# A sparse layer's first product: three tiles of tokens for four, and gates in six slots for eight

## The edit

The dense tokens are cut into three tiles of 406, 406 and 404 columns. The seven picks of gates of a pair now stand behind six tiles: picks 0 and 1 behind the first tile, 6 behind the sixth. `after` stays as it was and is still what VectorE's `body` walks through, with `low_part` of the next pair's second half behind `largest` of pick 6.

```diff
-    tiles = 4
-    width = tokens // tiles
+    tiles = 3
+    wide = -(-tokens // (2 * tiles)) * 2
+    edges = [min(n * wide, tokens) for n in range(tiles + 1)]
...
     after = ((0,), (1,), (2,), (3,), (4,), (5,), (6,), ())
+    in_tiles = ((0, 1), (2,), (3,), (4,), (5,), (6,))
+    in_second = ((2, 3), (4,), (5, 6))
...
-                        pe.matmul(acc[:, t, :width], w[p][:, a, c, :],
-                                  x1t[:, b, c, t * width:(t + 1) * width],
+                        pe.matmul(acc[:, t, :edges[t + 1] - edges[t]], w[p][:, a, c, :],
+                                  x1t[:, b, c, edges[t]:edges[t + 1]],
...
-                            gates(0, 0, t + 2)
+                            for k in ((2,), (3,), (4, 5))[t]:
+                                gates(0, 0, k)
...
                         if late:
-                            for k in ((2, 3), (4,), (5, 6), ())[t]:
+                            for k in in_second[t]:
                                 gates(1, 1, k)
                         elif more:
-                            for k in after[4 * p + t]:
+                            for k in in_tiles[tiles * p + t]:
                                 gates(i + 1, 1 - m, k)
```

More of the change, by code:

```diff
@@ L1777, in hidden_layer @@
         for t in range(tiles):
-            lo, hi = max(at, t * width), min(at + n, (t + 1) * width)
+            lo, hi = max(at, edges[t]), min(at + n, edges[t + 1])
             if lo < hi:
-                parts[t].append((k, n, lo - at, hi - at, lo - t * width, hi - t * width))
+                parts[t].append((k, n, lo - at, hi - at, lo - edges[t], hi - edges[t]))
     turned = sem("w1_turned")
@@ L1974, in evacuate @@
                     act.wait_ge(stored[p], 16 * (i + 1))
-                act.activation(h[p][:, t * width:(t + 1) * width], acc[:, t, :width], ACT.Relu).then_inc(h_out, 1)
+                act.activation(h[p][:, edges[t]:edges[t + 1]], acc[:, t, :edges[t + 1] - edges[t]],
+                               ACT.Relu).then_inc(h_out, 1)
             def signs(i, m, k):
```

## What the kernel has to compute

```python
inter = xf @ c1_w.T @ c2_w.T                     # 1600 x 3584, rank 16
blk = inter.reshape(B * T, n_blocks, SPARSITY)   # 56 groups of 64
idx = jnp.argmax(blk, axis=-1) + jnp.arange(0, INTER, SPARSITY)
w1_g = w1[idx]
w2_g = w2t[idx]
h = jax.nn.relu(jnp.einsum('bkm,bm->bk', w1_g, xf))
out = jnp.einsum('bk,bkm->bm', h, w2_g)
```

## Where the time went without the edit

| what | value |
|---|---|
| median of three runs | 3398.78 us |
| the profiled execution, its own time | 3397.29 us |
| its span | 3395.5 us |
| granted TensorE clock, mean share of the full one | 0.987 |
| busy over the span: TensorE, VectorE, ScalarE, GpSimd | 97%, 72%, 48%, 32% |
| first to last `sums` matmul | 2502.6 to 2992.9 us |
| stretch 2705 to 2740 us (35 us) of it: TensorE, VectorE, ScalarE, GpSimd busy | 34.33, 32.95, 23.36, 17.47 us |
| stretch 2740 to 2775 us (35 us): the same | 34.57, 32.87, 22.79, 18.32 us |

### One profiled run, no edit

How to read it: one execution, slowest core, us unless ns; L and a number is a source line. 1 busy time by engine, 2 the same in 40 slices (tenths; PEclk the granted TensorE clock), 3 DMA queues, 4 the chain that set the end, 5 groups by cost and what they waited for, 6 DMA issues and landing times. The chain is left out here.

```text
span 3395.5 us, 51461 instructions
## 1 busy us (share of the span) xinstructions
PE 3284.4 (97%) x17962; PEld 2931.7 (86%) x17962; DVE 2448.4 (72%) x4043; ACT 1626.8 (48%) x3371; POOL 1092.3 (32%) x1273
## 2 busy tenths in 40 slices
PE   8999999899999899999999999999979999999998
PEld 7888888799999899999999877877769999977877
DVE  6555567767866577777777776767748998977876
ACT  5333344334433477777777634423266666621120
POOL 0000000000000277777777411112013444546554
PEclk9999999999999999999999999999989999999999
DMA  4333333465444443344435366677436877899888
GB/s 146 101 106 105 100 99 98 112 187 136 111 119 125 116 115 111 94 114 115 112 95 140 100 164 165 148 176 161 164 126 220 297 279 285 283 326 347 290 273 310
DMA packets 427093, 566.44 MB, mean 167 GB/s; under 512 B 168724, under 2 KB 291092, under 8 KB 426740
## 3 DMA queue, kind: packets, MB, share of 16 engines
q1 hardware_dynamic: 365972, 357.89, 34.8%
q0 software_dynamic: 59824, 203.58, 19.6%
q10 hardware_dynamic: 1072, 2.10, 0.2%
HBM read 430.64 MB, written 139.40 MB: 168 GB/s over the span
## 5 line engine op out<-in xcount | busy, mean ns | idle before, releaser
L2498 PE MATMUL wo_bank<-wo_w,wo_l 128*128 128x512 f32 (+1 forms) x2124 | 484.6, 390 | 7.7 <-ACT wo_s L2589 6.7
L322 PE MATMUL kv_bank<-kv_wo,operands 128*128 128x512 f32 x2016 | 477.9, 393 | 2.5 <-ACT kv_scratch L434 2.5
L2498 PEld LDWEIGHTS wo_bank<-wo_w,wo_l 128*128 128x128 f32 (+1 forms) x2124 | 389.2, 183 | 102.9 <-issue 8.5
L844 PE MATMUL pr_bank<-pr_xo,operands 128*128 128x400 f32 x2304 | 433.8, 348 | 19.8 <-DVE pr_u L971 10.1
L322 PEld LDWEIGHTS kv_bank<-kv_wo,operands 128*128 128x128 f32 x2016 | 375.7, 188 | 79.2 <-issue 2.9
L844 PEld LDWEIGHTS pr_bank<-pr_xo,operands 128*128 128x128 f32 x2304 | 423.9, 190 | 22.7 <-issue 12.9
L1915 PE MATMUL hid_acc<-x1t,hid_w 128*128 128x304 f32 x2688 | 402.2, 306 | 11.7 <-DVE hid_w L2031 11.7
L1915 PEld LDWEIGHTS hid_acc<-x1t,hid_w 128*128 128x128 f32 x2688 | 384.2, 192 | 14.3 <-DVE hid_w L2031 6.3
L3069 PE MATMUL w_acc<-w_w,w_l 128*128 128x512 f32 (+1 forms) x1680 | 385.1, 391 | 7.9 <-DVE w_l L3018 5.2
L3069 PEld LDWEIGHTS w_acc<-w_w,w_l 128*128 128x128 f32 (+1 forms) x1680 | 308.0, 184 | 84.6 <-DVE w_l L3018 5.2
L27 PE MATMUL scores<-kt,q_parts 128*128 128x462 f32 x1152 | 337.5, 401 | 2.6 <-ACT probs L1404 2.6
(11 more groups left out here) (261 smaller groups left out, 5331.4 us busy)
## 6 DMA issues: line engine op xcount, KB each, us to landing
pair_raw<-in_L_xattn_Wq_dram SPq DMA_DIRECT2D x64, 512.0 KB, 6.1
q_scratch<-pr_out SPq DMA_DIRECT2D x128, 200.0 KB, 2.6
o_scratch<-wo_x SPq DMA_DIRECT2D x64, 400.0 KB, 3.8
q_raw<-q_scratch SPq DMA_DIRECT2D x64, 384.0 KB, 3.2
wo_raw<-o_scratch SPq DMA_DIRECT2D x24, 1024.0 KB, 5.7
stage<-in_ctx_dram SPq DMA_DIRECT2D x45, 512.0 KB, 4.0
shared<-in_L_xattn_Wo_dram SPq DMA_DIRECT2D x22, 1024.0 KB, 8.9
x_scratch<-wo_out POOLq DMA_DIRECT2D x72, 256.0 KB, 5.0
```

Source lines behind the costliest of these rows:

```text
L322: last = pe.matmul(bank[:, BANK[i], :], so[:, i, a, c, :], wo[i][:, e, c, :], start=(not opened and c == 0 and (a, e) == PAIRS[0]), stop=( ...
L844: last = pe.matmul(bank[:, BANK[i], :width], wo[:, i, a, c, :], xo[i][:, e, c, :], start=(not opened and c == 0 and (a, e) == PAIRS[0]), s ...
L2498: last = pe.matmul(acc(u, b, height(u)), operand(n, a)[:, c, :], w[:, slot, e, c, :], start=(opens and c == 0 and (a, e) == PAIRS[0]), sto ...
```

## Measured

Slower: a run takes 1.2% more time than it did.

The kernel with three tiles takes 3437.33 us (median of four runs, 3432.53 to 3442.58), the kernel before beside it 3397.05 us: 40.3 us slower, a ratio of 1.0118 with a 95% interval of 1.0101 to 1.0136.

A forecast was written before the change was run, and what follows sets the result against it. The prediction took a loop of TensorE and VectorE, 33.33 us a pair, to bound the stage. 3.0 us more in 12 turns, 36 us, less about 7 us back, made 29 us slower: 3428 us, 3412 to 3442.

The forecast's parts named there:

- A loop of 33.3 us ties TensorE and VectorE: From one pair's second block to the next: 12.25 us of TensorE and 21.08 us mostly of VectorE, 33.33 us.
- the later pick lengthens it by 3.0 us a pair, 36 us in 12: Pick 6 behind the last tile: TensorE's part grows from 12.25 to about 15.3 us, VectorE's stays; 36 us over 12 turns.
- TensorE waits 2.6 us for the low part at a pair's start: At the next pair's first tile: the low part ends 2.6 us after pick 6 began, with no tile left to cover it.
- Fewer, wider matmuls save 0.6 us a block, 17 us in all: TensorE's sums: a block goes from 96 x 150 = 14.4 us to 72 x 191 = 13.7 us; 17 us over 28 blocks.
- Shorter waits for rows and the first and last pairs give 7 us back: Waits for gathered rows in VectorE's part shrink, the first and last pairs gain a little: together about 7 us back.
- The earlier picks come no later than VectorE needs them: Gate picks ahead of pick 6 come in time, so VectorE's part of the loop stays at 21.08 us.

## Review

### Why the prediction was right, and which of its sizes were off

The prediction held in its direction and its mechanism. The main cause of the 40.3 us is the move of gate pick 6 from behind the seventh of eight tiles to behind the last tile of a pair. VectorE's program has the low part of the next weights, the masks and its sparse steps behind that pick, and it stood idle 2.64 us for it at the end of a pair. With this move alone, on the old four tiles of 304 columns, the kernel took 3440 us, 42.9 us over the kernel before; with the pick back one tile and pick 4 as early as before, three tiles took 3396.90 us, 2.4 us over it.

Point by point:

- *A loop of 33.3 us ties TensorE and VectorE (a pair's second block, pick 6, VectorE's chain, the low part of the next second block), and the later pick lengthens it by 3.0 us a pair, 36 us in 12.* Measured: 33.71 us a pair before, 36.59 after, 2.9 us and 34.6 us in all. TensorE's part went from 12.25 to 15.84 us (the prediction had 15.3), the part behind the pick from 21.08 to 19.80 us in a pair at full clock (the prediction had it stay). That the mean comes so close is in part luck: the two parts missed in opposite directions, and in seven of 12 pairs the second block did not wait for VectorE at all. There the wait at the pair's start and a slow tile behind it (24 weight loads in 5.9 us for 4.4, at half clock in part) set the pair, 36.6 to 36.8 us, where pairs at the full clock took 35.8 to 36.3 us.
- *TensorE waits 2.6 us for the low part at a pair's start.* The wait is there, 2.34 us in the matmul's row. But taking it away gains nothing: with the low part made ahead of the pick, the wait was gone and the kernel still took 3442 us. TensorE then waited 1.2 to 4.0 us for the second block's low part and 1.0 us for the masks.
- *Fewer, wider matmuls save 0.6 us a block, 17 us in all.* This is the term that was mis-sized. The 150 ns of a 304-column matmul came from busy time over the whole stage, half-clock stretches in it, and was set against 188 ns from another stage. At full clock 24 weight loads take 3.33 to 3.39 us at 304 columns and 4.30 to 4.42 us at 404 and 406. From the first load to the closing products, the tiles of a block add up to 13.78 us before (3.42 + 3.45 + 3.48 + 3.43) and 13.71 us after (4.53 + 4.59 + 4.59): 0.07 us a block, 2 us in all. The Trainium skill's "Perfetto Trace Analysis", section "Identifying the Most-Contended Engine", says that matmul busy time is no good measure of distance to the roofline. No run here shows that distance; here busy time misled on the pace, 150 ns a matmul against 13.78 / 96 = 144 ns from load to closing.
- *Shorter waits for rows and the first and last pairs give 7 us back.* From 2570 to 2945 us the waits for rows fell from 9.8 to 6.0 us. The rest of the 7 us is not seen: 34.6 us of the pairs and 35.6 us of the stage leave nothing to give back. This is the larger part of why 29 us were forecast for 40; the profiled execution, with 35.2 us, was the fastest of its four.
- *The earlier picks come no later than VectorE needs them.* This missed one. With three tiles and pick 6 put back one tile the kernel took 3412 us, still 15 us over the kernel before. VectorE then waited for pick 4, behind the second block's first tile, which came 1.17 us later after the block's start than in the kernel before. With a first tile of 304 columns, and 456 for the others, pick 4 came as early as before and the kernel took 3396.90 us, a ratio of 1.0004 (0.9994 to 1.0014). Slow tiles at the second block, in four of the last eleven pairs of the one run and in none of the other, went with it, so the 15 us are not the pick's delay alone.

So the three tiles themselves neither cost nor save anything that can be measured here; where the gates stand decides, and the width matters through the time at which a gate comes. VectorE's idle time for the gates parts the runs that lost some 40 us from the others, though it does not rank them (2570 to 2945 us of each span):

| kernel | us over the kernel before | VectorE's waits for gates, us |
|---|---|---|
| before | 0 | 11.0 |
| as changed | 40.3 | 52.3 |
| four tiles, pick 6 moved | 42.9 | 56.7 |
| three tiles, low part ahead of pick 6 | 45.0 | 43.5 |
| three tiles, low part ahead of pick 6, two dot products a pair cut short | 50.7 | 49.4 |
| three tiles, the stall filled with matmuls | 35.9 | 47.5 |
| three tiles, pick 6 one tile earlier | 15.1 | 20.2 |
| the same, tiles of 304, 456 and 456 | 2.4 | 12.1 |

Three views of that waiting, the kernel before, the changed kernel and the one with tiles of 304, 456 and 456 columns (engine, line, what it waited for: us in total, times, longest):

```profile
DVE hid_top L2040 <- PE gate L1897: 11.0, 16, 2.2
```

```profile
DVE hid_top L2045 <- PE gate L1900: 52.3, 37, 2.9
```

```profile
DVE hid_top L2045 <- PE gate L1900: 12.1, 22, 2.3
```

What stays open is what could shorten the chain behind pick 6. With two dot products of each pair cut to 64 columns, about 2 us of VectorE's work less, the time did not fall (3445 us, where it was 3442): VectorE waited for gathered rows instead. The part of the slow tiles in that isn't shown.

### What to carry to other kernels

Two engines that hand work to each other, each in the order of its program, can make a loop. Here, with TensorE 98% and VectorE 94% busy before the change, the loop's length set the pair, and not either engine's busy time. Before an instruction that another engine waits for is moved, find the last one that ended an idle stretch of that engine, and count what stands behind it in its program until the loop closes. Here a wait that was taken away at one place of the loop came back at another. A saving from fewer, larger matmuls is to be read from start to start at one clock, not from busy means of different stages.

### What the hardware showed beside

- TensorE's clock fell behind a wait of 2.5 us in an otherwise busy pair. In 9 of 12 pairs the first tile took 5.9 us for 4.4, at a granted clock of 0.50 for part of it (the lower of its two levels, 1.2 GHz); in three pairs with the same wait it stayed full. Behind shorter waits it fell in some pairs only: with pick 6 one tile earlier a tile behind 1.31 us of waiting took 6.21 us, and one behind 1.71 us took 4.64. In the changed kernel the fall cost nothing that can be told: with the wait filled by matmuls the clock stayed full at a pair's start and the time was 3433 us, ratio 1.0112 (1.0086 to 1.0137), beside 1.0118 (1.0101 to 1.0136).
- A matmul's time went with its columns, with nearly no fixed part: 13.78 us for 96 of 304 columns, 13.71 us for 72 of 404 to 406. The Trainium skill's "TensorE: Matmul & The Clock Gate", section "Back-to-back issue gap", gives N/2.4 + 2.5 ns for a single matmul's gap. By it, as an estimate, 24 matmuls fewer are worth 0.06 us a block; the trace agrees with 0.07 us. A matmul itself took longer than the formula's 129 ns at 304 columns and 172 ns at 406: 24 weight loads in 3.33 and 4.41 us are 139 and 184 ns each.
- The gathers had a pace of their own. With the short dot products GpSimd issued one row set each 1.25 us (0.95 us and 0.30 us before the next), and VectorE waited up to 2.2 us for one.
